# Direct f32 mixtures and second attention on packed rows

## The diff under test

1. Mixtures: no f16 split and no bounds. W1 of experts 0-3 lies on partitions 0-63, of experts 4-7 on 64-127; the tokens are turned once in f32 onto both row halves; each hidden piece is one f32 matmul on 64 rows, and the two row halves alternate. The layer norm's weights sum to zero over channels, so one channel is dropped and its row carries the bias: matmuls (`first_weights`, `first_biases`) make these weights on the chip for both mixtures, in the stretches of attention 1 and attention 2. No bias matmul is left in the mixture.
2. Gates come from a tanh on ScalarE and are spread by eight f32 matmuls for each half of tokens, against a selector of f16 parts before.
3. Each mixture runs one half of the tokens after the other, with half 1 begun in the middle of half 0.
4. Attention 2: centring is folded into the weights, the scale is applied with the rotary tables, queries and keys stay f32; the negated maximum is one row written by VectorE's reduction straight into the operand, two key heads at a time; two exponentials for each half.
5. The conv masks come as two rows, spread over the partitions by matmuls into PSUM; half of each W1 is loaded, and `w1b_3` is not.
6. Fewer matmuls on zeros.

Cut to its core:

```diff
...
+        def mix_tokens(dve, k):
+
+            l, h = k // HALF, k % HALF
+            i = NORM[l]
+            dve.wait_ge(n.rstd[i], h + 1)
+            dve.tensor_scalar(xp[:, k, :, 1:], twice(T[i][:, h, 1:]), mv[:, i, h, 0:1], lrstd[:, i, h, 0:1],
+                              ALU.subtract, ALU.mult).then_inc(m.xp, 1)
+
...
+        def mix_logits(pe, k):
+            pe.wait_ge(s.wg, 1)
+            pe.wait_ge(m.xpT, k + 1)
+            pe.matmul(bank(ROUTE_BANK)[:, PX:PX + E], xpT[0:C, k, :], wg[0:C, E * (k // HALF):E * (k // HALF) + E],
+                      start=True, stop=True).then_inc(m.lg, 1)
+
+        def mix_hidden(pe, k, step):
+
+            l = k // HALF
+            pe.wait_ge(m.xpT, k + 1)
+            if step == 0 and k % HALF == 0:
+                pe.wait_ge(s.w1[l], (2, 3)[l])
+            if k == 0 and step == 1:
+                pe.wait_ge(b.on, HALF)
+                pe.wait_ge(s.w1[1], 3)
+            if k:
+                pe.wait_ge(m.hid, 4 * (k - 1) + 2 * step + 2)
+            for i in range(2 * CH):
+                e, c = 2 * step + i // CH, i % CH
+                for r in range(2):
+                    last = pe.matmul(bank(HID_BANK + 2 * step + r)[:, PX * i:PX * i + PX], wc1[l][half_rows(r), e, 128 * c:128 * c + 128],
+                                     xpT[half_rows(r), k, :], start=True, stop=True)
+            last.then_inc(m.h, 1)
+
...
-        def bias_split(dve, ch, l):
-
-            bias = (part("late", "b1_2"), b1eff[:, :])[l]
-            if l == 1:
-                dve.wait_ge(s.b1, 2)
...
+        def mix_gates(pe, k):
+
+            pe.wait_ge(m.gate, k + 1)
+            for p in range(EP):
+                for i in range(2):
+                    last = pe.matmul(bank(ROUTE_BANK)[half_rows(i), PX * p:PX * p + PX],
+                                     gate[:, k, 2 * p + i:2 * p + i + 1].to_broadcast([128, C]), ident, start=True, stop=True)
+            last.then_inc(m.g_ps, 1)
...
-        def mix_hidden(pe, l, h, p):
-
-
-            k, units = EP * h + p, E * CH // EP
-            if k >= 2:
-                pe.wait_ge(m[l].hid, k - 1)
-            to = bank(HID_BANK + k % 2).rearrange("p (i x) -> p i x", x=PX)
-            pe.matmul(to, biasT[:, l, :], bias_sel[:, units * p:units * (p + 1)].unsqueeze(2).to_broadcast([BIAS_PARTS * E * CH, units, PX]),
-                      start=True, stop=False, skip_group_check=True)
-            pe.wait_ge(m[l].w1l, (2 * p + 1) * PIECES // E + 1)
-            pe.wait_ge(m[l].xT[h], 1)
-            for i in range(units):
-                e, c = 2 * p + i // CH, i % CH
-                tokens = mix[l].xT[:, PX * h:PX * h + PX]
-                pe.matmul(to[:, i, :], w1h[l][:, e, 128 * c:128 * c + 128], tokens, start=False, stop=False, skip_group_check=True)
-                last = pe.matmul(to[:, i, :], w1l[l][:, e, 128 * c:128 * c + 128], tokens, start=False, stop=True, skip_group_check=True)
-            last.then_inc(m[l].h, 1)
-
...
-        def mix_gates(pe, l, h):
-
-            pe.wait_ge(m[l].gT, h + 1)
-            if h == 1:
-                pe.wait_ge(m[l].gb, 1)
-            for p in range(EP):
-                last = pe.matmul(bank(GATE_BANK)[:, PX * p:PX * p + PX], selh[:, p, :], mix[l].gT[:, PX * h:PX * h + PX], start=True, stop=True)
-            last.then_inc(m[l].g_ps, 1)
...
+        WARM = {"start": 8, "masks": 1, "masked_images": 1, "first_scores": 2, "first_values": 1, "third_scores": 2, "third_probabilities": 1, "third_values": 3, "third_turned": 1, "third_query": 1}
...
-            for i in range(2):
-                cols = slice(NJ // 2 * HW * i, NJ // 2 * HW * (i + 1))
-                sp.dma_start(packs["mask"][:, cols], a["mask"][:, cols]).then_inc(ld.mask[i], 16)
...
-            sp.dma_start(w1[0][:, :, :], a["w1_2"].rearrange("p (e k) -> p e k", e=E)).then_inc(ld.w1_2, 16)
-            sp.dma_start(w1[1][:, :, :], a["w1_3"].rearrange("p (e k) -> p e k", e=E)).then_inc(ld.w1_3, 16)
+            for r in range(2):
+                sp.dma_start(w1[0][half_rows(r), :, :].rearrange("p e k -> p (e k)"), a["w1_2"][half_rows(r), EP * HID * r:EP * HID * (r + 1)])\
+                    .then_inc(ld.w1_2, 16)
             sp.dma_start(packs["late"][:, :], a["late"]).then_inc(load["late"], 16)
-            sp.dma_start(w1b[:, :, :], a["w1b_3"].rearrange("p (e k) -> p e k", e=E)).then_inc(ld.w1b_3, 16)
...
+            def first_weights(l, e):
+
+                to, start = w1_at(l, e)
+                for r in range(2):
+                    turn = less0[half_rows(r), :] if l == 0 else turn_lng[half_rows(r), e, :]
+                    pe.matmul(to[half_rows(r), :], turn, w1[l][half_rows(r), e, :], start=start, stop=False, skip_group_check=True)
+
+            def first_biases(l, e):
+                to, _ = w1_at(l, e)
+                for c in range(CH):
+                    for r in range(2):
+                        col = CH * (EP * r + e) + c
+                        last = pe.matmul(to[C * r:C * r + 1, PX * c:PX * c + PX], part("late", ("b1_2", "b1_3")[l])[:, col:col + 1], ident,
+                                         start=False, stop=True, skip_group_check=True)
+                last.then_inc(s.w1_ps[l], 1)
 
...
+            def with_maxima(h, i):
+
+                pe.wait_ge(b.mx, 2 * h + i + 1)
+                to = bank(2 * i + (4, 0)[h])[half_rows(i), (HW, 0)[h]:(HW, 0)[h] + HW]
...
+                    last = pe.matmul(to[:, PX * r:PX * r + PX],
+                                     turned[:, h, NKV * r + 2 * i:NKV * r + 2 * i + 2, :].rearrange("p g d -> p (g d)"), ident,
+                                     start=True, stop=True)
+                last.then_inc(b.qM_ps, 1)
...
+            with_maxima(0, 0)
+            first_weights(1, 2)
+            first_biases(1, 2)
+            turned_scores(0, 0)
+            with_maxima(0, 1)
+            first_weights(1, 3)
+            first_biases(1, 3)
+            turned_scores(0, 1)
...
+            mix_turn(pe, 0)
+            mix_logits(pe, 0)
+            mix_hidden(pe, 0, 0)
...
+            mix_hidden(pe, 0, 1)
+            mix_gates(pe, 0)
+            outputs(0, 0)
             mix_outputs(pe, 0, 1, 0)
...
+            mix_turn(pe, 1)
...
-            def largest(h, scores):
...
+            def largest(h, i):
...
+                if i == 0:
+                    dve.wait_ge(b.qk_ps, h + 1)
+                src = (PS[:, 4 + 2 * i:6 + 2 * i, 0:HW], PS[:, 2 * i:2 * i + 2, :])[h].rearrange("p g (r x) -> p g r x", r=PAR)
+                to = turned[:, h, 0:NH, HD].rearrange("p (r g) -> p r g", r=PAR)[:, :, 2 * i:2 * i + 2].rearrange("p r g -> p g r")
+                dve.tensor_reduce(to, src, AX.X, ALU.max, negate=True).then_inc(b.mx, 1)
+
...
```

More of the change, by code:

```diff
@@ L185, in build @@
[L185 to L207, removed]
@@ new lines, in mix_fold, with mix_residual @@
+        def mix_fold(pe, k, step):
+            pe.wait_ge(m.prod, 4 * k + 2 * step + 2)
+            for r in range(2):
+                for t in range(2):
+                    last = pe.matmul(sum_of(k)[half_rows(t), :], tmp[:, k, step + 2 * r, C * t:C * t + C], fold,
+                                     start=(step == 0 and r == 0), stop=(step == 1 and r == 1), skip_group_check=True)
+            if step == 1:
+                last.then_inc(m.out_ps, 1)
+        def mix_residual(dve, k, before, after):
+            h = k % HALF
+            dve.wait_ge(m.out_ps, k + 1)
+            dve.tensor_tensor(after[:, h, :], sum_of(k), before[:, h, :], ALU.add).then_inc(m.t, 1)
@@ L779, in _ @@
             keep_warm(pe, 0, WARM["start"])
+            pe.wait_ge(s.ones, 1)
+            pe.wait_ge(load["mask"], 32)
+            for i in range(2):
+                for r in range(2):
+                    last = pe.matmul(bank(1 + i)[half_rows(r), :], ones[C * r:C * r + 1, :],
+                                     part("mask", "mask")[C * r:C * r + 1, 512 * i:512 * i + 512], start=True, stop=True)
+                last.then_inc(s.mask_ps, 1)
+            keep_warm(pe, 0, WARM["masks"])
             pe.wait_ge(s.conv_w, 1)
@@ L827, in _ @@
-            keep_warm(pe, 7, WARM["first_residual"])
+                last = pe.matmul(bank(A1_S[h])[:, 0:HW], a1.q[half_rows(h), :], a1.k[half_rows(h), :], start=True, stop=True)
+            last.then_inc(g1.s_ps, 1)
+            for e in range(2, EP):
+                first_biases(0, e)
+            pe.wait_ge(s.base, 1)
+            for h in range(HALF):
+                pe.wait_ge(g1.p, h + 1)
+                for k in range(2):
+                    last = pe.transpose(bank(2 + h)[:, PX * k:PX * k + PX], a1.P[:, h, PX * k:PX * k + PX], ident)
+                last.then_inc(g1.pt_ps, 1)
@@ L866, in _ @@
-            pe.wait_ge(b.qT, 1)
-            pe.wait_ge(b.kT, 1)
-            for g in range(NKV):
-                for r in range(PAR):
-                    last = pe.matmul(bank(4 + g)[:, PX * r:PX * r + PX], QT[rows(g), 0, r, :], KT[rows(g), 0, :],
```

(130 more changed lines are left out.)

1252 lines of the change are left out of this document (491 added, 761 removed).

## The program it belongs to

```python
x = x + conv(_gn(x), mat1, mask, Alpha)          # 8 masks, each weights the image before a 64x64 product
x = x + attention_1(_gn(x))                      # one head, 256 x 256 scores
t = _to_tokens(x)
t = t + attention_2(_ln_t(t))                    # causal, rotary, 8 query heads of 8, 4 key heads
t = t + mixture_2(_ln_t(t))
t = t + attention_3(_ln_t(t))                    # causal, one head
t = t + mixture_3(_ln_t(t))

# mixture_2 (8 experts, the best 2 of each token count; every expert is computed)
gate_logits = xf @ Wg + bg
top_w, top_i = jax.lax.top_k(gate_logits, 2)
top_w = jax.nn.softmax(top_w, axis=-1)
for e in range(E):
    h = jax.nn.gelu(xf @ W1[e] + b1[e], approximate=False)      # 64 -> 256
    out = out + w_dense[:, e:e + 1] * (h @ W2[e] + b2[e])       # 256 -> 64
# mixture_3 is the same with a layer norm, gain and shift of its own per expert ahead of W1
```

## Baseline

| what | value |
|---|---|
| median of 3 runs | 107.99 us (107.73 to 109.64) |
| profiled execution, its slowest core: span | 106.4 us |
| spans of the cores in that execution | 94.5 to 106.4 us |
| median core of die 0, granted TensorE clock | 101.9 us, 0.766 |
| median core of die 1, granted TensorE clock | 96.0 us, 0.849 |
| TensorE matmul busy | 90.8 us (85%) |
| VectorE busy | 55.9 us (53%) |
| ScalarE busy | 38.1 us (36%) |
| GpSimd busy | 31.8 us (30%) |
| data moved in | 5.75 MB |
| 28 to 47 us (attention 2): TensorE, VectorE busy; clock | 13.6, 16.4 us; 0.90 |
| 47 to 79 us (mixture 2, start of attention 3): TensorE, VectorE busy; clock | 30.4, 15.9 us; 0.57 |
| 79 to 104.5 us (attention 3, mixture 3): TensorE, VectorE busy; clock | 23.5, 13.7 us; 0.87 |

### One profiled run, no edit

How to read it: one execution, slowest core, us unless ns; L and a number is a source line. 1 busy time by engine, 2 the same in 40 slices (tenths; PEclk the granted TensorE clock), 3 DMA queues, 4 the chain that set the end, 5 groups by cost and what they waited for, 6 DMA issues and landing times.

```text
span 106.4 us, 1809 instructions; the slowest of 8 cores (94.5 to 106.4 us)
## 1 busy us (share of the span) xinstructions
PE 90.8 (85%) x662; PEld 58.6 (55%) x662; DVE 55.9 (53%) x208; ACT 38.1 (36%) x77; POOL 31.8 (30%) x59
## 2 busy tenths in 40 slices
PE   5939799999873785694999999999996799999991
PEld 2215438473551543571686766776663367676681
DVE  0273423361389989787745068234276645528350
ACT  4000402685140559721442223202720372245420
POOL 7331042322009898084650060005002406002000
PEclk9995555555699579996555555555799975599999
DMA  3989999900000000000000000000000000000000
GB/s 63 267 206 270 326 336 317 342 35 0 6 3 0 0 0 0 6 3 0 0 0 9 0 0 0 0 0 0 0 6 0 0 0 3 0 0 6 0 12 12
DMA packets 2025, 5.93 MB, mean 56 GB/s; under 512 B 480, under 2 KB 736, under 8 KB 1760
## 3 DMA queue, kind: packets, MB, share of 16 engines
q1 hardware_dynamic: 1872, 5.69, 17.6%
q10 hardware_dynamic: 144, 0.13, 0.4%
HBM read 5.75 MB, written 0.07 MB: 55 GB/s over the span
## 4 chain that ended last, share of the span: by engine, by line
PE 69%; DVE 19%; DMA 4%; issue 2%; POOL 2%; ACT 1%; DVEq 0%
PE PS L644 12%; PE PS L267 7%; PE PS L542 7%; PE PS L535 7%; PE PS L543 5%; PE PS L665 5%; DMA Xg<-in_x_dram 4%; DVE b_top L1243 3%; PE PS L438 3%; PE PS L419 3%; PE PS L784 2%; DVE b_QK L1249 2%; PE PS L525 2%; PE PS L622 2%; PE PS L840 2%
## 5 line engine op out<-in xcount | busy, mean ns | idle before, releaser
L550 ACT ACTIVATE m_hid<-PS,w_inv 128x512 f32<-128x512 f32 x16 | 11.0, 686 | 24.6 <-PE PS L543 24.6
L267 PE MATMUL PS<-zeros 128*128 128x512 bf16 x37 | 14.7, 542 | 1.3 <-POOL zeros L712 1.3
L644 PE MATMUL PS<-m_hid,w 128*64 128x128 f32 x128 | 14.1, 366 | 0.0
L337 POOL TENSOR_TENSOR ln_rstd<-ln_var,nhalf 128x1 f32<-128x1 f32 x8 | 4.4, 553 | 30.2 <-DVE ln_var L332 30.2
L543 PE MATMUL PS<-m_xT,w1l 128*128 128x128 f16 x64 | 12.9, 279 | 0.0
L542 PE MATMUL PS<-m_xT,w1h 128*128 128x128 f16 x64 | 12.8, 277 | 0.0
L542 PEld LDWEIGHTS PS<-m_xT,w1h 128*128 128x128 f16 x64 | 7.7, 125 | 5.9 <-issue 5.9
L644 PEld LDWEIGHTS PS<-m_hid,w 128*64 128x64 f32 x128 | 9.8, 184 | 2.0 <-issue 1.3
L569 POOL TENSOR_TENSOR w1l<-w1t,w1h 128x512 f16<-128x512 f32 x8 | 9.2, 1155 | 1.0 <-ACT w1h L565 1.0
L535 PE MATMUL PS<-bias_sel,biasT 48*128 48x512 bf16 x16 | 8.5, 533 | 0.0
L267 PEld LDWEIGHTS PS<-zeros 128*128 128x128 bf16 x37 | 4.5, 134 | 7.1 <-issue 5.2
(11 more groups left out here) (220 smaller groups left out, 157.8 us busy)
## 6 DMA issues: line engine op xcount, KB each, us to landing
w<-in_w_dram SPq DMA_DIRECT2D x2, 1024.0 KB, 11.9
w<-in_w_dram SPq DMA_DIRECT2D x2, 512.0 KB, 16.1
pack_mask<-in_mask_dram SPq DMA_DIRECT2D x2, 256.0 KB, 5.2
w1b<-in_w1b_dram SPq DMA_DIRECT2D x1, 512.0 KB, 15.0
pack_late<-in_late_dram SPq DMA_DIRECT2D x1, 476.0 KB, 14.1
pack_attn<-in_attn_dram SPq DMA_DIRECT2D x1, 355.5 KB, 7.0
Xg<-in_x_dram SPq DMA_DIRECT2D x1, 320.0 KB, 3.9
pack_attn<-in_attn_dram SPq DMA_DIRECT2D x1, 240.0 KB, 7.2
```

What stands on the lines that cost most here:

```text
L267: pe.matmul(bank(at), zeros[:, 0:128], zeros[:, :], start=True, stop=True, skip_group_check=True)
L550: act.activation(mix[l].hid[:, h, units * p:units * (p + 1), :].rearrange("p i x -> p (i x)"), bank(HID_BANK + k % 2), ACT.Gelu, scale=w1_ ...
L644: last = pe.matmul(y_at(p)[C * r:C * r + C, :], w2[l][:, e, c, :], mix[l].hid[:, h, CH * e + c, :], start=(c == 0), stop=(c == CH - 1), sk ...
```

## On the chip

Run time went down by 16.6%.

| | before | after |
|---|---|---|
| median (lowest to highest) | 108.26 us (107.73 to 109.64), 4 runs | 90.56 us (89.91 to 90.75), 4 runs |
| ratio after / before | | 0.834 (95% interval 0.825 to 0.843) |
| profiled execution, slowest core | 106.4 us | 89.0 us |
| spans of the eight cores | 94.5 to 106.4 us | 83.9 to 89.0 us |
| granted clock of the eight cores, as recorded | 0.73 to 0.89 | 0.92 to 1.00 |

A forecast was written before the change was run, and what follows sets the result against it. VectorE's chain of small steps was taken to bound 28 to 47 us, nearly always busy TensorE the rest, half at the lower clock. 108 - 6 - 2 - 7.5 + 2.5 + 2 + 1 = 98, less one for stalls: 97 us, range 90 to 105.

The forecast's parts named there:

- at the clocks the two mixtures had: Both mixtures: the hidden-piece saving, 7.7 us at 0.5, counted as about 6 us at the clocks of the kernel before.
- denser f32 work would hold it at 0.5: Through attention 2: clock held at 0.5, weight preparation exposed, packed halves overlapping less, about 112 us; slower by over 2% 0.08.
- half of a 1.01 us pair: Mixtures: two packed 256-column f32 pairs took 1.01 us at 0.5; half, 0.5 us, times 32 is 16 us.
- the mixtures' hidden work: Both mixtures: hidden groups of 23.7 us at 0.5 become 16 us of packed f32 matmuls, about 6 us saved.
- the making of a hidden bias from the norm's shift: Mixtures: the hidden bias of the norm's shift is no longer made, another 2 us saved.
- the gates: Mixtures: eight f32 matmuls spread the gates, about 1 us more per half of tokens, 2.5 us of it exposed.
- the three terms: Mixtures: 6 us less hidden work, 2 us less for the norm-shift bias, 2.5 us more for the gates.
- VectorE's chain: Attention 2: splits of maxima and bias, bounds and the norm's separate scaling go, 7.5 us off VectorE's path.
- f32 scores: Attention 2: scores in f32 add 1 us.
- making weights in attention 1 and 2 together: Attention 1 and 2: making first weights takes some 8 us per mixture at 0.5, 2 us exposed.
- shorter stalls: Around the third attention: shorter stalls may take one more us, from 98 to 97 us.

## Review

### Why the prediction was right, and where it was not

The forecast was 97 us (90 to 105), from a sum of durations; measured were 90.56 us. The direction was right, and 90.56 us lies just inside the range, but by luck: the forecast was 7.6 us too low for all that lies ahead of the mixtures and 14 us too high for the rest, and the two errors partly cancelled.

**The main cause.** The kernel became faster in the two mixtures with attention 3 between them: from the first hidden piece to the end the slowest core took 55.9 us before and 35.4 us after, while all that lies ahead became 3.1 us longer (50.5 to 53.6 us). Of these 20.5 us some 12.4 are TensorE's clock and 8.1 are work. The parting rests on the spread of the cores before (48.5 us with 14.0 us at half clock, 60.2 us with 44.5 us), whose line meets full clock at 43.5 us, and on a second kernel, the one before with 55 more matmuls in its waits, whose eight cores give 43.3 us. It is an extrapolation: the cores nearest to full clock had 13.5 us at the lower level in the first kernel and 7.0 us in the second.

**The clock was the step that was missed.** The forecast took the clocks of the two mixtures as given ("at the clocks the two mixtures had") and asked about the clock only as a danger: that denser f32 work would hold it at 0.5. The runs showed the opposite. From the first hidden piece on, the cores before spent 13.5 to 44.5 us at half clock; after, none was at the lower level in the mixtures or the attention between them. Two things were seen to keep it. One is the absence of waits: with TensorE made to wait 2.24 and 0.46 us just ahead of mixture 2, six of eight cores fell to half clock and the kernel took 95.2 us; without the 11 matmuls on zeros that it keeps from attention 1 on, all eight fell during attention 3 and it took 93.4 us. The other is that the hidden pieces use both halves of the array's rows: with both halves of the packed hidden pieces on the same rows, and nothing else changed, four of eight cores lost the clock in mixture 2. The kernel before with 55 more matmuls in its waits went from 108.9 to 103.4 us, and in the profiled executions that was won ahead of attention 2, where its slowest core had no half clock on record; in the stretch of the mixtures its cores still spent 7 to 27 us at half clock. So filled waits alone do not give the mixtures their clock. Why the f16 order stays there so long is open; the bias matmuls are not the reason, as without them a core stayed low for 27.5 us.

The Trainium skill's page "TensorE: Matmul & The Clock Gate", in the section on the HAM clock gate, states that the clock has the two levels 1.2 and 2.4 GHz, that the low one is the default and that activity releases it. The two levels and the fall after a wait agree with these traces. That activity brings the clock back does not, as far as the profile's busy time shows activity: one core of the kernel before stood at 0.5 for 34.0 us with TensorE busy in 33.95 of them, while in the packed f32 order the clock came back after 3.5 to 7 us. The measurement decides here.

**Hidden pieces: right in kind; the rest of the mixtures' work was under-counted.** The forecast priced packed f32 pairs at half of a 1.01 us pair, expected the mixtures' hidden work to fall by 6 us and the making of a hidden bias from the norm's shift by 2 us, and gave back 2.5 us for the gates. At full clock eight pieces went from about 1.74 us to 1.15 us, 8 x 0.59 = 4.7 us. With both halves on the same rows they take 1.96 us, and the stretch 6.7 us more, so it is the packing that carries this term. The bias matmuls inside these pieces were worth 2.7 us at full clock, by the lines of the kernel before with and without them. The bias from the norm's shift took 1.00 us ahead of mixture 2 and 1.79 us at half clock in it. The gates' matmuls take 0.88 to 1.08 us for each half of tokens against 0.33 to 0.38 us at full clock before, so some 0.6 us more where 1 us was forecast. At equal clock the stretch lost 8.1 us of work against 5.5 us forecast for the three terms at the clocks of before. Hidden pieces and gates alone give -4.7 + 2.4 = -2.3 us, so more than half lies elsewhere. At full clock in mixture 3 the same share of the W2 products took 2 x 0.59 us before and 1.02 us after, and the sums of the gated products 1.23 us for a half of the tokens before and some 0.8 us after; the forecast named neither. What else is in the 8.1 us was not taken apart.

The same page of the Trainium skill, in the section "Packing small matmuls", says that matmuls on different row groups run at the same time. The 1.15 against 1.96 us agree.

**Attention 2: wrong.** The forecast took 7.5 us off VectorE's chain there, and added 1 us for f32 scores and 2 us for making weights in attention 1 and 2 together. VectorE's busy time did fall, from 19.2 to 8.0 us, but the stretch went from 22.8 to 22.5 us on the slowest core and from 21.3 to 22.4 us up to 22.5 us on the others. The failed step is to count what leaves one engine as time won without adding up the other: TensorE was busy 15.7 us of the stretch, with fillers, and got 21.5 us of serial work, 4.2 us of it mixture 3's weights and the rest scores, maxima, sums and values in f32 on a chain that hardly waits for VectorE. The 4.2 us alone are twice the 2 us that the forecast left exposed for both mixtures' weights.

**The start: left out.** Of the first 28 us the forecast counted only a share of the weights' making; it put the loads, the masks and the clock of this stretch at nothing. The first conv matmul moved from 7.2 to 11.2 us on the slowest core: the conv weights landed 6.9 us after their issue instead of 4.1 us, and spreading the masks takes 3.6 us of TensorE there (1.9 us on a core at full clock). Either wait hides the other, as asking for the conv weights first gave 91.7 us, no gain. The whole way to the projection of attention 2 became 3.3 us longer. In this stretch the slowest core is at half clock for some 24 us in both kernels, by the record or by the durations. In the kernel after, two cores whose clock rose 10 us sooner reached the projection 4.7 and 5.1 us sooner and ended at 84.3 and 83.9 us instead of 89.0 us.

So -7.5 + 1 + 2 us was forecast for what gave +3.1 us ahead of the mixtures, and -5.5 us and 1 us of shorter stalls for what gave -20.5 us, 12.4 of it by the clock.

### What to carry to other kernels

Ask of a change what it does to TensorE's granted clock, in both directions: compare cores of one execution by their time at the lower level, as the line through them prices the clock (here 0.3 to 0.5 us for each us at 0.5) and gives the length at full clock, which is where two kernels should be compared. Check a clock that reads as full at the start against durations: here the record began up to 24 us late. When work moves from VectorE to TensorE, add up the receiving engine for that stretch before booking the gain. Contractions over 64 rows belong in pairs on the two row halves: 1.15 us against 1.96 us for the same eight f32 matmuls.

### What the runs showed of the hardware that was not expected

TensorE stayed at half clock for 34.0 us on one core of the kernel before while the records show it busy 33.95 us, and was busy for 20.50 of 20.50 us at half clock in the kernel with filled waits. Core 1 of the kernel before, by stretch:

```profile
core 1: us, PE busy (x) PEld busy (x) DVE busy (x) ACT busy (x) POOL busy (x), PEclk, DMA share, GB/s
41.00:44.00 3.00, 1.40 (x9) 0.49 (x9) 2.50 (x5) 0.80 (x2) 1.85 (x2) 1.00 0.00 0
44.00:78.00 34.00, 33.95 (x194) 23.25 (x194) 15.62 (x71) 9.81 (x17) 7.24 (x9) 0.50 0.01 1
```

Ahead of the fall TensorE had been busy for 1.40 of 3.00 us; behind it hardly a gap is left, and the clock does not come back until attention 3. A wait of 2.24 us, with 0.46 us more right behind it, was enough to lose the clock on six of eight cores.

Four f32 matmuls of one row by 512 columns, which alternate between the two row halves and the two column halves, took 1.93 us on a core at full clock and 3.68 us on cores that were at the lower level by all their durations. These cores were reported at a clock of 1.00, as their record had not begun.

The clock of the start has its price, too. In the kernel after, the two cores with the shortest time at the lower level (about 14 us) ended at 83.9 and 84.3 us, the two with 18 to 19 us (13.5 us of it on record) at 87.1 and 87.8 us, the three with 23 to 24 us at 88.6, 88.6 and 89.0 us. From the first conv matmul to the projection of attention 2 one of the first took 15.8 us and the last 19.9 us, with 10 us less and more at half clock: an estimated 0.4 us for each us, although loads are waited for. Nothing was run to raise the clock sooner in this kernel.
